# Attention loop: next step's transposes ahead of the first scores, key projection and rotation ahead of the last rough products

**Profiler page.** One profiled execution on the slowest core, in us unless ns is written; L12 is line 12 of the kernel. 1 busy time (PEld: TensorE's weight loads), 2 busy tenths in 40 slices (PEclk: granted clock), 3 DMA queues, 4 the chain that ended last, 5 costly groups with the idle time before them and its releaser, 6 DMA issues.

```text
span 1521.2 us, 41277 instructions
## 1 busy us (share of the span) xinstructions
PE 1337.8 (88%) x12036; PEld 1052.9 (69%) x12036; DVE 1168.6 (77%) x4289; ACT 912.5 (60%) x2430; POOL 777.4 (51%) x1209
## 2 busy tenths in 40 slices
PE   4546579977999999999999999999999999999997
PEld 4445457854777777777777777777777777777775
DVE  3555564437898888888888888888888888888883
ACT  4455344635666666666666666666666666666664
POOL 2334501204565656555565656565656555565654
PEclk9677789989999999999999999999999999999998
DMA  8233333224101010101010100101010101010100
GB/s 248 86 99 111 99 86 94 79 82 111 27 21 40 11 39 8 41 6 43 7 41 18 29 22 25 31 16 39 9 39 8 41 5 43 7 41 19 29 14 10
DMA packets 108258, 69.32 MB, mean 46 GB/s; under 512 B 31489, under 2 KB 99073, under 8 KB 108129
## 3 DMA queue, kind: packets, MB, share of 16 engines
q1 hardware_dynamic: 104032, 59.62, 14.2%
q0 software_dynamic: 4096, 8.40, 1.8%
HBM read 39.92 MB, written 27.66 MB: 44 GB/s over the span
## 4 chain that ended last, share of the span: by engine, by line
PE 30%; DVE 25%; issue 11%; ACT 10%; DVEq 1%; POOL 0%; SPq 0%; DMA 0%; ACTq 0%; POOLq 0%
PE av L1397 6%; DVE junk L1728 5%; DVE kw L1695 5%; DVE qt L1690 5%; ACT qt L1570 5%; PE pj L1244 5%; PE dn L1397 4%; PE sc L1370 3%; PE mx L1413 2%; DVE qb L1685 2%; ACT vw L1530 2%; PE sc L1371 1%; PE mx L1320 1%; PE mx L1356 1%; DVE mtok L1747 1%
## 5 line engine op out<-in xcount | busy, mean ns | idle before, releaser
L1890 POOL TENSOR_SCALAR_AFFINE_SELECT prob<-prob 128x256 f32<-128x256 f32 x512 | 226.6, 466 | 379.8 <-ACT prob L1575 379.8
L1728 DVE CUSTOM_DVE_ANT_0 junk<-mx,const 128x128 bf16<-128x128 f32 (+1 forms) x1024 | 303.2, 352 | 15.5 <-PE mx L1321 14.9
L1575 ACT ACTIVATE prob<-sc 128x384 f32<-128x384 f32 x512 | 235.0, 484 | 121.1 <-PE sc L1371 118.0
L1570 ACT COPY qt<-mx 32x256 f32<-32x256 f32 x256 | 92.6, 362 | 184.3 <-PE mx L1356 179.6
L1370 PE MATMUL sc<-qt,k 128*128 128x256 f32 x512 | 164.4, 403 | 16.1 <-ACT prob L1575 14.5
L1370 PE MATMUL sc<-qt,kw 128*128 128x256 f32 x512 | 156.9, 388 | 0.0
L1882 POOL TENSOR_TENSOR tok_k<-rcos_k,rsin_k 128x256 f32<-128x256 f32 x128 | 118.2, 944 | 53.5 <-DVE rsin_k L1671 53.5
L1690 DVE COPY qt<-pj 32x256 f32<-32x256 f32 x256 | 107.9, 421 | 13.7 <-PE pj L1250 5.8
L1695 DVE COPY kw<-pj 32x256 f32<-32x256 f32 x256 | 107.9, 422 | 8.0
L1765 DVE SCALAR_TENSOR_TENSOR o<-mx,gcur,rden 128x256 f32<-128x256 f32 x64 | 31.0, 484 | 106.8 <-ACT rden L1553 55.5
L1397 PE MATMUL dn<-prob,const 128*32 128x256 f32 (+1 forms) x2048 | 111.3, 332 | 0.2 <-POOL prob L1890 0.2
(11 more groups left out here) (249 smaller groups left out, 3556.2 us busy)
## 6 DMA issues: line engine op xcount, KB each, us to landing
xin<-xs_d SPq DMA_DIRECT2D x71, 64.0 KB, 1.8
ys_d<-ty SPq DMA_DIRECT2D x71, 64.0 KB, 1.7
xt_d<-xhl SPq DMA_DIRECT2D x16, 256.0 KB, 2.6
nt_d<-nhl SPq DMA_DIRECT2D x16, 256.0 KB, 2.9
a_nt<-nt_d SPq DMA_DIRECT2D x16, 256.0 KB, 2.8
a_nk<-nt_d SPq DMA_DIRECT2D x16, 256.0 KB, 2.7
a_xt<-xt_d SPq DMA_DIRECT2D x16, 256.0 KB, 2.7
vc<-vs_d SPq DMA_DIRECT2D x256, 4.0 KB
```

The costliest lines, as they stand in the source:

```text
L1570: nc.scalar.copy(qt[g % 2][D:P, i, :], mx[0][i * 32:(i + 1) * 32, 0:T]).then_inc(s["mrow"], 1)
L1575: nc.scalar.activation(prob[g % 2][:, i, j, :], sc[:, j, 0:TQ], ACT.Exp, scale=SCALE).then_inc(s["exp_done"], 1)
L1728: nc.vector.tensor_tensor_reduce(out=junk[:, n, 0:width], in0=bank[:, at:at + width], in1=cst("mask")[:, T - width:T], scale=1.0, scalar=- ...
L1890: ins = nc.gpsimd.affine_select(out=at[j], in_=at[j], compare_op=ALU.is_ge, fill=0.0, base=0, pattern=[[0, 2], [1, P]], channel_multiplier=-1)
```

**Timings so far.**

| what | value |
|---|---|
| three timed runs | 1521.07, 1525.91, 1524.36 us (median 1524.36) |
| the profiled execution | 1522.94 us, span 1521.2 us |
| busy over the span: PE, DVE, ACT, POOL | 88%, 77%, 60%, 51% |
| busy in one step, 1000.0 to 1017.2 us: PE, DVE, ACT, POOL | 16.48, 15.63, 11.51, 10.97 us |
| PE busy, 460 to 1500 us; granted clock | 990.22 of 1040 us; 1.00 |
| four key rotations on DVE (L1670, L1671), timeline | 1015.54 to 1016.95 us |
| last two maxima on DVE (L1728), timeline | 1014.85 to 1015.62 us |
| ACT copies of the maxima's rows (L1570) in a step | 1.52 us, 2.81 us idle before them |

**Reference program.**

```python
x = L0_attn_x                       # 16 x 256 x 128
xn = _layernorm(x)
x = x + attn(xn) + ffn(xn)          # ffn: 8 experts, top 2, and a shared one

def attn(x):                        # 16 heads, 96 wide (32 plain + 64 rotated), values 32 wide
    q  = concat(nq @ w_dq_nope, rope(nq @ w_dq_rope))      # nq = rms(x @ w_cq)
    k1 = concat(ckv @ w_dk_nope, rope(x @ w_krope) / 16)   # ckv = rms(x @ w_ckv)
    v1 = ckv @ w_dv
    kw, vw = x @ w_wink (64 of 96 columns rotated), x @ w_winv
    ks, vs = sel @ w_selk, sel @ w_selv                    # sel: 32 best tokens by x @ w_imp
    a1 = softmax(causal(q k1 / sqrt(96))) v1
    a2 = softmax(q ks / sqrt(96)) vs
    a3 = softmax(causal(q kw / sqrt(96))) vw
    return (g0 * a1 + g1 * a2 + g2 * a3) @ w_proj
```

**Modification.** Four orders change. On TensorE the next step's query transposes go ahead of the first scores and its key transposes ahead of the second; the key projection of the step after next goes ahead of the last rough products (`rough 6`). ScalarE's copies follow the same order, and its copies of the window values go ahead of the copies of the maxima. On VectorE the key rotation goes ahead of the last two maxima, which get a part of their own (4).

```diff
 # TensorE, body
                         prep, ahead = stages(last, g)
+                        if prep:
+                            q_transposes(*n)
                         scores(b, g, 0, range(2), prep)
                         if prep:
-                            q_transposes(*n)
+                            kw_transposes(*n)
                         scores(b, g, 1, range(2))
-                        if prep:
-                            kw_transposes(*n)
...
                         weigh(b, g, 1, True)
+                        if ahead:
+                            kw_project(*m)
                         if prep:
                             rough(*n, 6)
-                        if ahead:
-                            kw_project(*m)
                         weigh(b, g, 1, False).then_inc(s["av_ps"], 1)
 # ScalarE, body
+                        if prep:
+                            transposed(*n, "trq_ps", "qt_ready", qt)
                         exps(b, g, 0)
                         if prep:
-                            transposed(*n, "trq_ps", "qt_ready", qt)
+                            transposed(*n, "trk_ps", "kt_ready", kw)
                         exps(b, g, 1)
-                        if prep:
-                            transposed(*n, "trk_ps", "kt_ready", kw)
                         exps(b, g, 2)
...
+                        if ahead:
+                            k_copies(*m)
                         if prep:
                             max_rows(*n)
-                        if ahead:
-                            k_copies(*m)
 # VectorE, maxima and body
-                    done = [(0, 1, 7, 11)[part]]
+                    done = [(0, 1, 7, 11, 15)[part]]
...
                     if part == 3:
                         early(5, 2, mx[1])
+                    if part == 4:
                         late(6, 3, mx[0])
...
                             maxima(*n, 3)
                         if ahead:
                             rotate_k(*m)
+                        if prep:
+                            maxima(*n, 4)
+                        if ahead:
                             latent_keys(*m)
 # VectorE, before the loop
                 maxima(0, 0, 3)
+                maxima(0, 0, 4)
```

**Outcome.** Change in run time: +5.5%.

The changed kernel took 1608.18 us (median of four runs, 1607.89 to 1609.40) against 1524.85 us before: 1.055 times as long, 95% interval 1.0533 to 1.0572, or 83 us more. The profiled execution spans 1606.1 us.

The account below looks back on a forecast made before the run. A loop through ScalarE, VectorE and TensorE was taken to bound each 17.2 us step; +0.5 us (tail) and +0.75 us (front), about +1.25 us in 63 steps, +79 us on 1524 us, gave 1603 us, range 1550 to 1645 us.

Parts of the forecast that it names:

- The sum: Per attention step: +0.5 us at its end and +0.75 us at its start, about +1.25 us in each of 63 steps, +79 us.
- Tail: End of a step: last maxima behind key projection and rotation, their transposes 0.95 us later, value copies 0.43 us off; net +0.5 us.
- The credit: End of a step: the value copies leave ScalarE's part of the loop, 0.43 us less per step.
- Front: Start of a step: head 1's scores follow the key's plain projection, first rough products 1.3 to 1.7 us later, maxima 0.6 to 0.9.
- The even +1.25 us: Every attention step: +0.5 and +0.75 us added, the same in each of 63 steps, +79 us in all.
- The head of the step: Start of a step on TensorE: transposes put there only fill time in which TensorE is ahead of ScalarE; no cost.
- The other side: Whole loop: TensorE, 95% busy, sets the pace, moved work fills its waits, 27 us of copies come off, 1497 us; faster 0.10.

**Why the prediction was right.**

The change removes nothing and adds nothing; it reorders. The main cause of the +83 us is work that could run put behind work that must wait, in two places. In the front of a step, head 1's scores now stand behind the key's plain projection, which waits for VectorE's rows, and start 3.67 us after ScalarE's logarithm, from which a step is counted here, instead of 1.29. In the tail, the last maxima stand behind the key rotation, which waits for the key projection. With the new order of the front alone the kernel took 1572.3 us against 1524 (+48 us); with that of the tail alone 1554.7 us (+31 us). Together that is +79 of +83 us. About 9 of the 83 us lie in six steps in which TensorE's granted clock fell to half; with the new front alone one step did, so that most of what the halves lack is probably this.

- **The outcome.** Forecast was 1603 us, within 1550 to 1645, and slower with a chance of 0.85. Measured was 1608.18 us. The sum was +0.75 us a step for the front and +0.5 for the tail, in 63 steps. The two runs give 48 / 63 = 0.76 and 31 / 63 = 0.49 us, but as means over steps that differ: the agreement is in part luck, as the next points show.
- **Tail.** The forecast said that VectorE waits about 0.4 us for the key projection, rotates, and takes the last maxima only then, so that their transposes come 0.95 us later, less 0.43 us of value copies that leave ScalarE's part of the loop. In a plain step VectorE waited 0.46 us and the stretch from the first maximum to the transposes grew by 0.95 us. The credit was 0.32 us, not 0.43: the distance from the transposes to the next logarithm went from 2.34 to 2.02 us.
- **Front, the term that was mis-sized.** The forecast said that the key's plain projection waits for VectorE's rows in any order, that head 1's scores, which used to fill this wait, now come behind it, that the first rough products come 1.3 to 1.7 us later, and that VectorE's first maximum moves by 0.6 to 0.9 us in every step. The products came 1.48 us later (6.91 us after the logarithm instead of 5.43). But the steps differ. VectorE takes the maximum 0.40 us after the products' start at the earliest, as the steps where it waits show. In the two plain steps of a sequence it used to take it 1.41 us after, so that about 1.0 us was slack, and the maximum moved by 0.47 us. In the step with the output projection, whose matmuls stand ahead of the products on TensorE, it was 0.40 us: no slack, and the maximum moved by 1.30 us (7.67 to 8.97). The even +1.25 us was really +1.10, +1.10, +1.78 and, in the first step of a sequence, +1.53; the mean, 1.38, came out near because the errors offset each other.
- **A cost it did not have.** The sum has no term for TensorE's granted clock. The first step of a sequence took 19.3 to 19.6 us where the granted clock held, about +0.9 us, and 20.8 to 21.1 where it fell to half, about +2.4. Without the six falls, some 9 us, the 83 us would be an estimated 74, against the forecast's 79.
- **A step it left out.** It counted one way to the late scores. There are two, and each is enough. With the key transposes put back behind head 1's scores, and all else changed, the kernel still took 1584.8 us: ScalarE's query copies stood ahead of head 0's exponentials, and head 1's scores waited 1.00 us for these. With ScalarE's copies put back too it took 1555.0 us. With only these put right and the keys left ahead it took 1632.4 us. The forecast mentioned that the exponentials lose the copies between them, but named no path by which this delays the scores.
- **The head of the step.** That the query transposes put ahead of the first scores on TensorE only use waiting time was forecast. With the new tail and these transposes alone left of the front the kernel took 1555.0 us, without them 1554.7: no cost that these runs can tell. The page "Perfetto Trace Analysis" of the Trainium skill, section "Sequencer Loop", describes each engine's sequencer as pushing instructions into a queue where each waits for its semaphores. The traces agree: in the changed kernel head 1's scores, whose operands were there and whose bank was free once head 0's exponentials were done, stood still behind a projection that waited 0.54 us.
- **The other side.** The rival was that TensorE, 95% busy in the loop, sets the pace, so that its waits fill and the kernel falls to 1497 us. The waits did not fill: the kernel took 1608 us, and TensorE's share of the span fell from 88% to 84%. Its busy share had been no proof that it sets the pace.

**What to carry to other kernels.**

Before moving a piece of work ahead in an engine's order, ask what it waits for at its new place and what then stands behind it: the wait at 3.2 us of a step was harmless while head 1's scores stood ahead of it; put behind it they came 2.4 us later, and the first rough products 1.5 us later. Two engines that feed each other (scores and their exponentials here, through a bank that has to come free) are best looked at together: from the changed kernel's 1608 us, TensorE and ScalarE put right for the key alone gave 1585 us, ScalarE's first exponentials alone put right gave 1632, and both put right 1555. Slack differs between the steps of one loop; read it in each kind of step before multiplying a cost by the number of steps.

**What was not expected of the hardware.**

**The granted clock fell inside the loop.** In six of the changed kernel's first steps of a sequence the matmuls behind TensorE's wait for VectorE's rows took 1.5 to 1.8 times as long. The windows of one such first step, and of another of the same kernel; the columns are the stretch, its length, busy us of PE, PEld, DVE, ACT and POOL, the granted clock, and the DMA share and rate:

```profile
989.00:993.20 4.20, 2.00 (x13) 1.50 (x11) 2.17 (x5) 3.70 (x8) 1.02 (x3) 1.00 0.00 2
993.20:996.50 3.30, 3.27 (x11) 2.91 (x12) 2.96 (x7) 0.49 (x1) 0.00 (x0) 0.52 0.01 2
996.50:1001.00 4.50, 4.50 (x40) 4.18 (x38) 2.27 (x11) 3.15 (x7) 1.95 (x5) 0.97 0.00 0
...
1144.50:1148.70 4.20, 1.96 (x13) 1.45 (x11) 2.19 (x6) 3.65 (x8) 0.97 (x3) 1.00 0.00 2
1148.70:1152.00 3.30, 3.29 (x20) 2.97 (x21) 3.14 (x7) 1.45 (x3) 0.67 (x2) 1.00 0.01 2
```

And the timeline of TensorE, the same two steps:

```profile
993.23 0.96 PE L1250 MATMUL pj<-a_xt,wn 128*128 128x256 f32 x3 [1.65 <-DVE qt L1690]
993.99 1.05 PE L1370 MATMUL sc<-qt,k 128*128 128x256 f32 x2
...
1148.71 0.63 PE L1250 MATMUL pj<-a_xt,wn 128*128 128x256 f32 x3 [1.67 <-DVE qt L1690]
1149.17 0.59 PE L1370 MATMUL sc<-qt,k 128*128 128x256 f32 x2
```

Both steps wait 0.57 us for the query copies and then 1.65 or 1.67 us for VectorE's rows. One finds a clock of 0.52 behind it, half rate (1.2 of 2.4 GHz), and 11 matmuls fall into the 3.3 us where the other has 20; the step lasts 21.07 us against 19.50. Six steps at about 1.5 us are some 9 of the 83 us. Before, where the longest such wait was 1.27 us, and with the new tail alone, where it was 1.04, no step of the loop showed it. In the changed kernel with ScalarE's first exponentials put back ahead of its query copies, where TensorE waits 1.74 us in every step, nine first steps did and no other. In the kernel before with TensorE's key projection alone moved ahead of the last rough products, six did, behind waits of 1.72 to 2.04 us, and steps with waits of up to 1.94 us did not. With the new front alone one did, behind the longest of its waits (1.88 us). The shortest wait with a fall behind it was 1.47 us, but many waits longer than that had none: its length alone does not decide. These counts are of one profiled execution of each kernel. The page "TensorE: Matmul & The Clock Gate" of the Trainium skill, section "HAM oscillation — how this bites in real kernels", tells of a kernel whose matmuls start at the low clock again after every wait for their data. These rows agree that a wait can bring the low clock back, but not that every one does: of two nearly equal steps one was hit and the other not. Which step is hit was not settled.

**The end of the loop's body is dear on VectorE.** Between its last operation of a sequence and the first normalisation of the next 2.04 to 2.37 us pass at each of the thirteen turns of the loop (it runs over the 14 sequences between the first and the last), in all eight kernels, shown as "issue" or as a wait for ScalarE's reciprocal that had by then been done (in the kernel before it ends 0.86 us after the logarithm). The two other changes of sequence stand at the loop's two ends, with no turn of it; there 0.88 us passed in the kernel before. So every kernel here pays for the turn, the one before too: its first steps took 18.42 to 18.74 us behind a turn and 17.25 and 17.26 without, 1.2 us less, which over thirteen turns is an estimated 17 us of its 1524.85. When VectorE is done later the 2 us move along: with the key projection alone moved, VectorE ended 0.76 us after the logarithm, and the normalisation came about 3.0 us after it instead of 2.1 to 2.4. What fills those 2 us was not taken apart.
